# Post-LN layer on eight cores: the last layer norm in halves on three engines, and bias rows, gate rows, shift, residual and transposes in other places

**Profiler page.** One profiled execution on the slowest core, in us unless ns is written; L12 is line 12 of the kernel. 1 busy time (PEld: TensorE's weight loads), 2 busy tenths in 40 slices (PEclk: granted clock), 3 DMA queues, 4 the chain that ended last, 5 costly groups with the idle time before them and its releaser, 6 DMA issues.

```text
span 151.3 us, 4856 instructions; the slowest of 8 cores (143.5 to 151.3 us)
## 1 busy us (share of the span) xinstructions
PE 128.2 (85%) x1977; PEld 94.1 (62%) x1977; DVE 103.7 (69%) x259; ACT 66.4 (44%) x141; POOL 89.5 (59%) x106
## 2 busy tenths in 40 slices
PE   6398999989999999978996995949989978899900
PEld 2134455757776777656875784739869866787800
DVE  6152998888999889858778234854647297797352
ACT  2213354434445666567324162197645361644100
POOL 8920759767996698985993336675260546660030
PEclk9999999999999999999997589995999999999985
DMA  4700263672111123120000179000005940002002
GB/s 89 206 0 0 53 125 75 151 126 65 55 26 42 52 56 66 54 56 4 4 4 4 50 204 293 12 4 0 0 4 47 343 170 0 2 2 74 0 0 69
DMA packets 12874, 9.79 MB, mean 65 GB/s; under 512 B 6562, under 2 KB 10404, under 8 KB 12852
## 3 DMA queue, kind: packets, MB, share of 16 engines
q1 hardware_dynamic: 12416, 9.28, 24.0%
q10 hardware_dynamic: 436, 0.20, 0.6%
HBM read 7.77 MB, written 0.56 MB: 55 GB/s over the span
## 4 chain that ended last, share of the span: by engine, by line
PE 49%; DVE 21%; issue 11%; POOL 7%; ACT 6%; DMA 3%; ACTq 1%; POOLq 1%; DVEq 0%
PE bank_b L518 15%; PE bank_o L518 12%; PE bank_kv L518 11%; PE bank_a L518 5%; DVE q_hl L1096 4%; POOL xe L469 3%; DMA rows_in_sb<-in_bq 3%; DVE qbd_bf L1102 3%; PE bank_kv L554 2%; DVE xn_sb L1052 2%; ACT x L847 2%; DVE rowmax L1002 2%; PE bank_m L518 2%; POOL q_hl L474 2%; DVE rden L1008 1%
## 5 line engine op out<-in xcount | busy, mean ns | idle before, releaser
L433 POOL TENSOR_TENSOR maxmask<-rowmax,mask 128x512 bf16<-128x512 f32 x28 | 28.7, 1045 | 11.6 <-issue 7.8
L469 POOL TENSOR_TENSOR xe<-xt_sb,gate_b 128x512 f32<-128x512 f32 x16 | 20.3, 1279 | 17.4 <-DMA gate_b<-gate_dram 11.6
L840 ACT ACTIVATE probs<-bank_b 128x512 f32<-128x512 f32 x32 | 17.5, 597 | 14.4 <-PE bank_b L518 14.4
L518 PEld LDWEIGHTS bank_kv<-w_sb,qbd_bf 128*128 128x128 f32 x144 | 19.4, 199 | 5.9 <-DVE qbd_bf L1102 2.6
L518 PE MATMUL bank_kv<-w_sb,qbd_bf 128*128 128x128 f32 x144 | 20.3, 285 | 3.1 <-issue 1.9
L1002 DVE TENSOR_REDUCE rowmax<-bank_a 128x4 f32<-128x512 f32 x32 | 20.5, 681 | 1.1 <-PE bank_a L518 1.0
L518 PE MATMUL bank_b<-qbd_hl,kt_hi 32*128 32x256 f32 x128 | 16.7, 338 | 0.8 <-issue 0.4
L1096 DVE TENSOR_TENSOR q_hl<-xe,q_hl 128x512 fp32r<-128x512 f32 x14 | 12.9, 920 | 4.4 <-ACT q_hl L880 4.4
L880 ACT ACTIVATE q_hl<-xe 128x512 fp32r<-128x512 f32 x16 | 10.1, 629 | 11.9 <-POOL xe L469 10.6
L518 PEld LDWEIGHTS bank_b<-qbd_hl,kt_hi 32*128 32x128 f32 x128 | 10.0, 190 | 5.7 <-issue 2.6
L518 PE MATMUL bank_a<-q_hl,w_hi 128*128 128x512 f32 x36 | 12.0, 414 | 1.0 <-DVE q_hl L1096 1.0
(11 more groups left out here) (139 smaller groups left out, 296.3 us busy)
## 6 DMA issues: line engine op xcount, KB each, us to landing
gate_b<-gate_dram SPq DMA_DIRECT2D x16, 256.0 KB, 6.8
gate_b<-in_w SPq DMA_DIRECT2D x6, 192.0 KB, 3.2
qbd_hl<-q_hl SPq DMA_DIRECT2D x8, 112.0 KB, 2.2
w_sb<-in_w SPq DMA_DIRECT2D x3, 192.0 KB, 2.6
xt_sb<-in_x_t SPq DMA_DIRECT2D x2, 256.0 KB, 5.4
xn_sb<-in_x SPq DMA_DIRECT2D x2, 256.0 KB, 4.5
out_y<-xn_sb SPq DMA_DIRECT2D x4, 128.0 KB, 1.9
table<-in_consts SPq DMA_DIRECT2D x1, 386.0 KB, 5.9
```

The costliest lines, as they stand in the source:

```text
L433: pool.tensor_tensor(maxmask[:, i % 2, g], rowmax[:, i % 2, g].unsqueeze(2).to_broadcast([P, PAIRS, P]), mask_of(s, k).unsqueeze(1).to_bro ...
L469: pool.tensor_tensor(x_of(n), x1t[:, u, :], gate_b[u][:, ORDER[e], :], ALU.mult).then_inc(xe_ready, 1)
L518: return pe.matmul(out_, lhs, rhs, start=start, stop=stop, skip_group_check=True)
L840: act.activation(probs[:, i % 2, PER_BANK * g:PER_BANK * (g + 1)].rearrange("p h q -> p (h q)"), bank_b[g][:], ACT.Exp, scale=SCALE).then_ ...
```

**Starting point.**

| | before |
|---|---|
| time, median of 3 runs | 152.71 us (151.53 to 154.12) |
| the profiled execution's own time | 153.06 us |
| span of its slowest core (core 5) | 151.3 us; the other cores 143.5 to 150.8 |
| mean granted TensorE clock, core 5 | 0.950 of full speed; all cores 0.950 to 0.978 |
| PE busy | 128.2 us, 85% |
| DVE busy | 103.7 us, 69% |
| GpSimd (POOL) busy | 89.5 us, 59% |
| ScalarE (ACT) busy | 66.4 us, 44% |
| chain that ended last | PE 49%, DVE 21%, issue 11%, POOL 7%, ACT 6%, DMA 3% |

**Reference program.**

```python
q, k, v = (heads(x @ W.T + b) for W, b in ((Wq, bq), (Wk, bk), (Wv, bv)))    # 16 heads of 8
_, idx = top_k(where(causal, key_scores, -inf), 64)
idx = minimum(idx, pos)
probs = softmax(q . k[idx] / sqrt(8))
x = layernorm(x + (probs . v[idx]) @ Wo.T + bo)
scores = softmax(x @ gate_w.T)
top_scores, sel = top_k(scores, 2)
out = silu(x @ w1s) * (x @ w3s) @ w2s                                        # shared expert
for e in range(8):
    xe = where(sel == e, x * top_score, 0)
    out += (silu(xe @ w1[e]) * (xe @ w3[e])) @ w2[e]
x = layernorm(x + out)
```

**Patch.**

- The two transfers of bias rows at the start go from the end of the list on ScalarE's queue to the second and third place on SyncE's.
- `WARM`, the number of filler matmuls at each place: after the bias rows 1 for 6, and ahead of turn 1's last part 3 for 4. The old last entry had no use.
- Of the eight 256 KB broadcasts of gate rows of a unit, all were issued at once; now row e waits until row e-2 has been used.
- The shift of the first norm, -mean times the inverse deviation, is computed on GpSimd behind the inverse deviation instead of on VectorE.
- The residual and the moments of one tile (sequence 1, tile 2) move on VectorE from turn 14 to turn 15.
- The transposes of the second unit's tokens move on TensorE from behind `down(1)` to between `up(3)` and `down(2)`.
- In the last norm of the second unit the four tiles are two halves. The second half's down matmuls go to another bank (`bank_m`), the first half is signalled when its own last matmul is done, moments and inverse deviations are taken by halves, the last tile is normalised on ScalarE with a shift from VectorE and is stored from ScalarE's queue, and the other stores are by halves and tiles from SyncE's. The first unit's two stores keep their time.

```diff
...
@@ -286,7 +288,7 @@
 
         BY_POOL = (0, 1, 6)
 
-        WARM = (8, 6, 3, 4, 4, 3)
+        WARM = (8, 1, 3, 4, 3)
 
         def wait(eng, s, count):
 
@@ -329,6 +331,9 @@
         def mask_of(s, k):
             return mask0 if k == 0 else mask[:, s, k - 1, :]
 
+        def ffn_bank(u, t):
+            return bank_m if u == 1 and t >= UT // 2 else bank_kv[u]
+
         def turned_bank(u):
             return bank_kv[0] if u == 0 else bank_m
 
@@ -341,12 +346,21 @@
 
         def x_of(n):
             return x1t[:, n // NE, :] if n % NE == 0 else xe[:, n % 2, :]
+
+        def store(eng, u, tiles):
+
+            half = TILES // UNITS
+            s, at_ = tiles[0] // half, half * u + tiles[0] % half
+            eng.dma_start(out[s].rearrange("(t p) c -> p t c", p=P)[:, at_:at_ + len(tiles), :],
+                          y_sb[:, u, tiles[0]:tiles[-1] + 1, :]).then_inc(y_out, 16)
 
         block = ctx.enter_context(nc.Block())
 
         @block.sync
         def _(sp):
             sp.dma_start(xt_sb[:, 0, :], x_t[0]).then_inc(xt_in[0], 16)
+            sp.dma_start(rows_in_sb[:, C:C + KVS], b_kvs).then_inc(rows_in, 16)
+            sp.dma_start(rows_in_sb[:, 0:C], bq.rearrange("c o -> o c")).then_inc(rows_in, 16)
             sp.dma_start(table[:, 0:n_early], consts[:, 0:n_early]).then_inc(table_in, 16)
             sp.dma_start(xt_sb[:, 1, :], x_t[1]).then_inc(xt_in[1], 16)
             sp.wait_ge(qbd_zeroed, ZEROING)
@@ -386,16 +400,13 @@
                 if u == 0:
                     sp.wait_ge(w_lo_ready, len(W_PIECES))
                 for e in range(EXPERTS):
+                    wait(sp, xe_ready, EXPERTS * u + e - 1 if e > 1 else 0)
                     sp.dma_start(gate_b[u][:, e, :], gate_dram[u, e].partition_broadcast(P)).then_inc(gate_in[u][e], 16)
 
-            half = TILES // UNITS
-            for u in range(UNITS):
-
-                sp.wait_ge(y_ready, u + 1)
-                for s in range(SEQS):
-                    sp.dma_start(out[s].rearrange("(t p) c -> p t c", p=P)[:, half * u:half * (u + 1), :],
-                                 y_sb[:, u, half * s:half * (s + 1), :]).then_inc(y_out, 16)
-            sp.wait_ge(y_out, 16 * UNITS * SEQS)
+            for part, (u, tiles) in enumerate([(0, [0, 1]), (0, [2, 3]), (1, [0, 1]), (1, [2])]):
+                sp.wait_ge(y_ready, max(part, 1))
+                store(sp, u, tiles)
+            sp.wait_ge(y_out, 16 * 5)
 
         @block.gpsimd
         def _(pool):
@@ -449,8 +460,16 @@
                 if sets == 0:
                     wait(pool, x1_ready, u)
                 pool.tensor_tensor(var[:, sets], mv[:, sets, :, 1], eps[:], ALU.add).then_inc(added, 1)
+                if sets == 0:
+                    pool.tensor_scalar(less_mean[:], mv[:, 0, :, 0], -1.0, None, ALU.mult).then_inc(less_ready, 1)
                 pool.wait_ge(added, u + 1)
                 pool.tensor_tensor(rstd[:, sets], var[:, sets], minus_half[:], ALU.pow).then_inc(ready, 1)
+
+            def shift1(u):
+
+                pool.wait_ge(rstd_ready, u + 1)
+                pool.wait_ge(less_ready, u + 1)
+                pool.tensor_tensor(shift[:], less_mean[:], rstd[:, 0], ALU.mult).then_inc(shift_ready, 1)
 
             def gates_compare(u):
 
@@ -485,6 +504,7 @@
                     spread_values(turn_of(i - 1)[0], turn_of(i - 1)[1] + 2)
                 if i == 11:
                     inverse_deviation(0, 0, mv_ready, UT, var_done, rstd_ready)
+                    shift1(0)
                 if i == 14:
                     gates_compare(0)
                 if i < TURNS:
@@ -503,6 +523,7 @@
             for n in range(N_UP):
                 if n == 3:
                     inverse_deviation(1, 0, mv_ready, UT, var_done, rstd_ready)
+                    shift1(1)
                 if n == NE + 4:
                     inverse_deviation(0, 1, mv2_ready, 1, var2_done, rstd2_ready)
                 scale_x(n)
@@ -510,7 +531,11 @@
                     lower_x(1)
                 elif n > 2 and n - 1 in BY_POOL:
                     lower_x(n - 1)
-            inverse_deviation(1, 1, mv2_ready, 1, var2_done, rstd2_ready)
+            for h, of in enumerate([slice(0, UT // 2), slice(UT // 2, UT)]):
+                pool.wait_ge(mv2_ready, UNITS + h)
+                pool.tensor_tensor(var[:, 1, of], mv[:, 1, of, 1], eps[:, of], ALU.add).then_inc(var2_done, 1)
+                pool.wait_ge(var2_done, UNITS + h)
+                pool.tensor_tensor(rstd[:, 1, of], var[:, 1, of], minus_half[:, of], ALU.pow).then_inc(rstd2_ready, 1)
 
         @block.tensor
         def _(pe):
@@ -719,9 +744,13 @@
                     pe.wait_ge(gate_rows_ready, 1)
                     pe.wait_ge(w2_in, 16 * 3)
                     pe.wait_ge(kt_lo_ready, nth(SEQS - 1, NCAND))
+                if n == NE:
+                    use_bank_m(z2_ready, 3)
                 for t in range(UT):
-                    last = mm(bank_kv[u][:, t * C:(t + 1) * C], hid[:, n % 2, t * P:(t + 1) * P], w2_sb[:, ORDER[e], :],
-                              start=e == 0 and t == 0, stop=e == NE - 1)
+                    last = mm(ffn_bank(u, t)[:, t * C:(t + 1) * C], hid[:, n % 2, t * P:(t + 1) * P], w2_sb[:, ORDER[e], :],
+                              start=e == 0 and (t == 0 or u == 1 and t == UT // 2), stop=e == NE - 1)
+                    if n == N_UP - 1 and t == UT // 2 - 1:
+                        last.then_inc(ffn_done, 1)
                 if e == NE - 1:
                     last.then_inc(ffn_done, 1)
 
@@ -789,10 +818,10 @@
             for n in range(N_UP):
                 if 2 <= n + 1 < N_UP:
                     up(n + 1)
+                if n == 2:
+                    turn_x1(1)
                 if n:
                     down(n)
-                if n == 1:
-                    turn_x1(1)
                 if n == 2:
                     gate_logits(1)
                 if n == 4:
@@ -802,8 +831,6 @@
         def _(act):
             act.dma_start(wk_in_sb[:], w_kvs[:, 0:C]).then_inc(wk_in, 16)
             act.dma_start(wkvs_sb[:, C:KVS], w_kvs[:, C:KVS]).then_inc(wkvs_in, 16)
-            act.dma_start(rows_in_sb[:, C:C + KVS], b_kvs).then_inc(rows_in, 16)
-            act.dma_start(rows_in_sb[:, 0:C], bq.rearrange("c o -> o c")).then_inc(rows_in, 16)
             act.dma_start(wq_in_sb[:], wq_t).then_inc(wq_in, 16)
 
             act.wait_ge(half_set, 3)
@@ -929,6 +956,12 @@
                     exp_gates(1)
                 if n == 4:
                     copy_gates(1)
+            act.wait_ge(z2_ready, UNITS + 1)
+            act.wait_ge(shift2_ready, 1)
+            act.activation(y_sb[:, 1, UT - 1, :], z2[:, 1, UT - 1, :], ACT.Identity, bias=shift[:, UT - 1:UT],
+                           scale=rstd[:, 1, UT - 1:UT]).then_inc(y_act_ready, 1)
+            act.wait_ge(y_act_ready, 1)
+            store(act, 1, [UT - 1])
 
         @block.vector
         def _(dve):
@@ -1030,28 +1063,33 @@
                 dve.wait_ge(stats_done, n)
                 dve.bn_aggr(mv[:, 0, j, :], stats[:, 0, j, :]).then_inc(mv_ready, 1)
 
-            def shift1(u):
-                dve.wait_ge(rstd_ready, u + 1)
-                wait(dve, x1_ready, u)
-                dve.scalar_tensor_tensor(shift[:], mv[:, 0, :, 0], -1.0, rstd[:, 0], ALU.mult, ALU.mult).then_inc(shift_ready, 1)
-
             def norm2_moments(u):
-                dve.wait_ge(ffn_done, u + 1)
-                dve.tensor_tensor(z2[:, u], bank_kv[u][:].rearrange("p (t c) -> p t c", c=C), x1[:, u], ALU.add).then_inc(z2_ready, 1)
-                dve.wait_ge(z2_ready, u + 1)
-                for t in range(UT):
-                    dve.bn_stats(stats[:, 1, t, :], z2[:, u, t, :]).then_inc(stats2_done, 1)
-                dve.wait_ge(stats2_done, UT * (u + 1))
-                for t in range(UT):
-                    last = dve.bn_aggr(mv[:, 1, t, :], stats[:, 1, t, :])
-                last.then_inc(mv2_ready, 1)
-
-            def norm2(u):
-                dve.wait_ge(rstd2_ready, u + 1)
-                for t in range(UT):
+
+                halves = [slice(0, UT)] if u == 0 else [slice(0, UT // 2), slice(UT // 2, UT)]
+                for h, of in enumerate(halves):
+                    dve.wait_ge(ffn_done, u + h + 1)
+                    dve.tensor_tensor(z2[:, u, of], ffn_bank(u, of.start)[:].rearrange("p (t c) -> p t c", c=C)[:, of], x1[:, u, of],
+                                      ALU.add).then_inc(z2_ready, 1)
+                    dve.wait_ge(z2_ready, u + h + 1)
+                    for t in range(of.start, of.stop):
+                        dve.bn_stats(stats[:, 1, t, :], z2[:, u, t, :]).then_inc(stats2_done, 1)
+                    dve.wait_ge(stats2_done, UT * u + of.stop)
+                    for t in range(of.start, of.stop):
+                        last = dve.bn_aggr(mv[:, 1, t, :], stats[:, 1, t, :])
+                    last.then_inc(mv2_ready, 1)
+
+            def norm2(u, tiles, inverse_ready):
```

(27 more changed lines are left out.)

**Effect.** Faster: a run takes 4.3% less time than it did.

| | before | after |
|---|---|---|
| time, median | 152.78 us (151.53 to 154.12) | 145.90 us (145.42 to 146.63) |
| ratio, with its 95% interval | | 0.957 (0.951 to 0.963) |
| the profiled execution's own time | 153.06 us | 146.63 us |
| span of its slowest core | 151.3 us (core 5) | 144.6 us (core 7) |
| mean granted TensorE clock, all cores | 0.950 to 0.978 | 0.956 to 0.993 |

The change makes the kernel 6.9 us faster. The engines do the same work as before, so the gain is waits and filler that are gone. Run again later, with other runs of the kernel before beside it, the changed kernel took 144.36 us against 152.63 us, ratio 0.940 (0.933 to 0.946).

The account below looks back on a forecast made before the run. No single bound: TensorE is busy 85% of the span, but the last-ending chain of waits leaves it at hand-overs. Terms sum to 6.4 us, less about 0.9 for overlap: 5.5 us, to 147.2 us, range 143.8 to 150.6.

Parts of the forecast that it names:

- The start: From the bias rows' landing to the first projection: fewer filler matmuls and earlier rows, counted as 2.4 us.
- The bias rows: At the start: rows issued some 0.7 us earlier give about 0.4 us.
- The fillers: Ahead of the first projection: five of six filler matmuls, 0.46 us each, go; about 2.2 us.
- cold start: First turns: without its filler TensorE stays at the lower clock; with late gate rows, together up to 8 us lost.
- The end: Last norm, 4.5 us long: in halves it starts before the last matmuls end; about 1.3 us, stores included.
- The shift: First norm: 1.22 us on VectorE becomes a short GpSimd operation; 0.4 us, mostly in the first unit.
- The residual: Middle: with one tile's residual and moments moved behind it, VectorE releases the value matmuls sooner; 0.6 us.
- The transposes: Middle: TensorE waited 2.09 us for them at 100.83; the next up step now goes first; 0.8 us.
- The gate rows: Middle: GpSimd waited 6.98 us until 119.06; two in flight, the first lands sooner; 0.4 us.
- The clock: Slices after two TensorE waits, granted 0.5: if it stays up, another 1 to 3 us; counted 0.5.
- The prediction's way to the other side: First turns at the lower clock without filler, and gate rows landing late: together 8 us lost, ending at 155.5 us.
- The middle: Value matmuls, shift, transposes, granted clock and gate rows: counted as 0.6, 0.4, 0.8, 0.5 and 0.4 us.

**Why the prediction came out right in sum, and where its terms were off.**

**The main cause is the start.** The kernel before with nothing but the earlier bias rows and the fewer fillers took 148.7 us against 152.6 us, 3.9 us less, of the 6.9 us first measured for the whole change and 8.3 us measured for it beside that run. Everything later hangs on the first projection, through TensorE's program order, and no later stretch takes the gain back: from the first rough queries to the first norm it took 51.6 us before and 51.7 us in that kernel.

**The start was forecast as 2.4 us; at the queries it was 3.2 us (3.2 to 4.3 in the eight profiles that have it), and both its terms were mis-sized, in opposite directions.** The bias rows were put at 0.4 us, from an issue 0.65 us earlier (2.27 to 1.62 us). The step that failed was to carry the issue's lead over to the chain. The rows were ready at 4.3 us for 7.6 on the median core (5.19 for 6.94 on the slowest core of each kernel). On ScalarE's queue they had stood third and fourth of five, behind two weight transfers; on the other queue one transfer is ahead of them. Which of order, queue and the traffic of the other transfers makes this lead was not tried.

Not all of it reached the chain. The first operation on the rows is a copy of 128 numbers on VectorE. It ended at 8.48 us on all eight cores before and at 6.74 us on all eight after, 1.74 us earlier, whenever it had begun. Core 0 of the changed kernel, then core 5 of the kernel before:

```profile
3.58 3.09 POOL L417 MEMSET qbd_hl<- 128x3584 f32 x1
4.02 2.72 DVE L974 COPY bq_row<-rows_in_sb 1x128 f32<-1x128 f32 x1 [0.48 <-DMA rows_in_sb<-in_bq]
```

```profile
6.61 1.80 POOL L407 MEMSET qbd_hl<- 128x2048 f32 x1
6.94 1.54 DVE L941 COPY bq_row<-rows_in_sb 1x128 f32<-1x128 f32 x1 [3.40 <-DMA rows_in_sb<-in_bq]
```

Each time the copy ends 0.07 us behind the end of a GpSimd memset (6.67 and 8.41 us). So do 86 of the 88 copies in the eleven profiles, within 0.1 us; the two others began at 8.33 and 8.38 us, as the last memset ended, and took 0.26 and 0.27 us. Three of the 64 copies with early rows still ended at 8.48 us, and the queries of these cores came at 12.2 to 12.3 us. That the copy is held by the memset is read from these times; no run moved the memsets.

The fillers were put at five times 0.457 us, 2.2 us. Six took 2.74 us and one takes 0.61, so 2.1 us went; but the query matmuls behind them, 1.2 us on the median core before, now took 1.9 us, and 0.7 us came back. With 1.74 us of the copy that makes the 3.2 us. With the fillers alone taken away the queries came 1.3 us earlier and the time fell by 2.9 us. On core 0 the granted clock was 1.00 in 12 to 14 us with them and 0.50 without, and the query matmuls took 1.02 and 1.92 us. The Trainium skill says the same in "TensorE: Matmul & The Clock Gate", part 1, "What's actually happening": the throttled state is the default, and activity releases it. The trace agrees on four cores, with fillers as the activity; on two others the query matmuls took 1.91 us behind six fillers too. The prediction's cold start, TensorE at the lower clock without its filler, is this 0.7 us at the queries. The time gained 2.2 to 4.3 us by its interval, more than the 1.3 us at the queries. The latest core gained 1.6 us there (14.5 to 12.9 us); where the rest comes from stays open.

**The end was forecast as 1.3 us and gave 1.5 us.** From the last silu to the end it took 10.03 us before, 8.53 us after, and 10.03 us with this part undone. The first half's sum now starts beside the last down matmuls, and its normalising hides behind the second inverse deviation, as the prediction said. In the time, the end added to the start gave 2.1 us.

**The shift: 0.4 us forecast, 0.5 to 0.6 us measured**, as the stretch from the queries to the first norm in every kernel with and without it. The operation had 512 numbers and took 1.0 to 1.2 us on VectorE beside a working GpSimd. The Trainium skill, "SBUF — State Buffer", "SBUF: two separate sides", gives a reason: a VectorE operation with two SBUF inputs and a GpSimd operation that reads SBUF share a port pair under an exclusive lock, held for the whole instruction. The trace fits: on core 7 of the kernel before, the shift ran from 65.09 to 66.09 us and GpSimd's operation beside it from 65.03 to 66.07, and a VectorE operation of the same kind at the end of the changed kernel, on one column and with GpSimd idle, took 0.16 us. The lock itself no run isolates.

**The residual: 0.6 us forecast, and no gain seen by itself.** The wait ahead of the value matmuls does go, and the stretch to silu 0 shrinks from 5.94 to 5.22 us on the median core. But the next new input that TensorE needs is the first gate row, whose transfer starts when the gate rows are written, ahead of all this. With the residual put back, silu 1 came 11.5 us behind the gate rows, with it moved 11.9 us: the 0.7 us turned into wait for the transfer. What the move does remove is the fall of the clock behind that wait. With the residual at its old place 6 of 40 cores took 8.5 us for that stretch, at its new one none of 48, and in three of the five profiles such a core was the slowest. Since the slowest core sets the time, this may be part of what the middle gives; with the residual alone put back the ratio was 0.941, against 0.957 and 0.940 for the changed kernel, which shows no loss.

**The transposes: 0.8 us forecast, nothing measured.** The step that failed was to take TensorE's wait of 2.09 us, with the next up step behind it, as time lost by that step. The up step had its own wait: with the transposes put back, its expert's split was done only 0.25 us before the transposes began, on the median core. TensorE waited 1.1 us for them on the median core, and the stretch from silu 1 to silu 5 was not longer but a little shorter, 15.3 against 15.7 us.

**The gate rows: 0.4 us forecast, two effects that nearly cancel.** The first row comes sooner: silu 1 stands 11.9 us behind the gate rows with two in flight and 12.6 with all in flight. The later ones come late: on core 7 GpSimd waited for rows 24.4 us in 10 waits with two in flight, against 12.6 us in 3 with all. What that costs differs from core to core: from silu 3 to silu 5 every core took 7.9 us with all rows in flight, and 8.0 to 11.3 us with two. The three cores above 10.5 us are the three where a product that waited for its row fell beside the comparison for the second unit's gates. Core 7 of the changed kernel:

```profile
100.42 1.29 POOL L488 TENSOR_TENSOR xe<-xt_sb,gate_b 128x512 f32<-128x512 f32 x1 [2.19 <-DMA gate_b<-gate_dram]
...
100.52 1.47 DVE L1119 TENSOR_TENSOR ahead_by<-lexp 128x256 f32<-128x256 f32 x1 [0.53 <-ACT lexp L886]
...
103.68 1.26 PE L543 MATMUL bank_kv<-w_sb,qbd_bf 128*128 128x128 f32 x8 [2.23 <-DVE qbd_bf L1140]
```

VectorE spends 1.44 to 1.48 us on the comparison on these three cores and 0.42 to 0.57 on the other five; in the kernel before it took 0.94 to 0.98 us on seven cores and 0.43 on one. It is only a part of TensorE's wait of 2.23 us here: the silu that the hidden product needs ended at 102.40 us, and the hidden product began 0.54 us later. What makes the rest of these cores' stretch was not separated. The prediction's way to the other side named the late rows and priced them, with the cold start, at 8 us, to 155.5 us (from 147.2 us that would be 155.2). The late rows cost about 1.2 us from silu 3 to silu 5 on the median core, and the sooner first row meets a part of it.

**The clock: 0.5 us forecast.** The mean granted clock of the cores rose from 0.964 to 0.978, and the low slices ahead of the first up step went, but new ones came, on core 7 from 104 to 112 us, behind waits of TensorE of 2.23 and 1.24 us. What it gives could not be told apart from the waits that cause it.

**What stays open.** Start and end alone took 146.65 us, the whole change 144.36 us on the same chip. These 2.3 us (3.1 by the ratios) belong to the four middle parts together; only the shift's 0.5 to 0.6 us are placed. The gate rows could hold much of it or nothing: with all of a unit in flight again the ratio was 0.956 (0.948 to 0.964), no loss against the changed kernel's 0.957 and 2.5 us against its 0.940, and the two were not timed side by side. For the same kernel the ratio was 0.957 in one group and 0.940 in another, more than most single middle parts can be worth. The forecast of 5.5 us was 1.4 us short of the first measurement and 2.8 of the second. The start gave 0.8 to 1.5 us more than forecast and the end 0.2 to 0.8. The middle was forecast at 2.7 us, ahead of the 0.9 us taken off the whole sum, and gave 2.3 together, but two of its terms, the residual and the transposes, showed nothing when undone: that it comes near is luck.

**What to carry to other kernels.**

Look first at what stands ahead of the first real work: filler and the order of small transfers in a queue delay everything behind them, and with the start alone changed its gain reached the end nearly whole, 3.9 us of 4.3 at the queries. Then look at what the first small operations run beside: here a copy of 128 numbers ended when a memset on another engine did. A wait removed in the middle is worth only what the next wait on that engine leaves; read from the trace when the next input was started, since a transfer that started earlier lands when it lands, whatever wait is gone ahead of its use. Where the slowest of eight cores sets the time, compare stretches on all cores and put the changed kernel into the same group as its variants before small parts are judged.

**What the runs showed of the hardware that was not expected.**

- The bias rows, the last of them issued 0.65 us earlier and on another queue, were ready 3.3 us earlier on the median core (4.3 for 7.6 us).
- A copy of 128 numbers on VectorE took 0.26 us where the last of GpSimd's memsets was ending and up to 4.0 us beside them; on 86 of 88 cores it ended within 0.1 us of the end of one, at 6.74 or 8.48 us.
- The same query matmuls took 1.02 us on four cores behind six fillers (1.39 to 1.91 us on the other four) and 1.83 to 1.92 us on all eight behind one, with the bias rows late in both; on core 0 the granted clock was 1.00 and 0.50. The durations are the surer sign: on core 5 of the kernel before the granted clock reads 1.00 from 9 to 14 us, and the query matmuls took 1.39 us.
- A 256 KB broadcast took 6.8 us from issue to landing in the median with all eight of a unit issued at once, and 4.1 us with two in flight (slowest core of each kernel); GpSimd waited more often all the same, 10 times for 3 on core 7.
- One kernel, timed on two occasions, gave ratios of 0.957 and 0.940 to the kernel beside it, with intervals of 0.006 and 0.007 either side.
